# A megakernel's state-space stage: half of the output projection is issued one slot later, inside the chunk loop

## The chip, the cores and the metric

One core of a Trainium2 chip. The metric is the device time of one execution in microseconds, lower is better: before, the median of 3 runs is 2656.35 us (2655.91 to 2662.77).

## The reference

The program is a two-layer network on 4096 tokens of width 256. Cut to what matters here, the state-space mixer of the first layer:

```
proj = xn @ W_in.T + b_in                 # gate 2048 | hBC 2304 | dt 32
hBC  = silu(conv(hBC, 4 taps))            # h 2048 (32 heads x 64) | B 128 | C 128
dt   = softplus(dt + dt_bias);  A_cum = cumsum(A * dt) within a chunk of tokens
y    = (C B^T * exp(A_cum differences)) @ (h dt)      # inside a chunk
     + (C @ state) * exp(A_cum) + D * h               # from the state so far
g    = y * silu(gate)
g    = g * rsqrt(mean(g * g) + eps) * norm_w
out  = g @ W_out.T + b_out                            # 2048 -> 256
```

The other phases (layer norms, two routed expert layers, a second attention, joins) are not touched.

## The kernel before

`ssd_phase` computes this mixer. It takes the tokens in NB = 16 blocks of 256 (two tiles of 128, t = 0 and 1) and the 32 heads in NQ = 4 quarters of 8 heads, that is 4 chunks of 128 channels each (CQ = 4). A pair (block i, quarter q) is a unit of work, and `slots` (L630) runs a software pipeline of depth 2 over the 64 units: in slot n, `w` is unit n, `u` unit n-1 and `v` unit n-2, and each engine runs its `body(w, u, v)`. For `w` the tap projections (`project`) and the exponentials of decay rows are made, for `u` the gate projections, the transpositions, the parts from the state and inside the chunk, for `v` the rest of the output projection. Each engine is one instruction stream in program order, and semaphores with counts (`Events`) order them against each other; nothing is planned at run time.

A step s = 2q + t is a quarter and a tile. The parts that the argument touches:

- PE, chunk loop (c = 0 to 3): `project_gate` of chunk c into `gp` (one buffer, freed by ACT's `gate`), `project` of a tap chunk into `hp` where one is due (`fresh`: 2 of the 4 chunks in quarters 1 to 3 of `w`, all 4 in quarter 0), then `turn`, the transposition of chunk c of `hT` into `tr`. `tr` is one buffer: `turn` waits for the `keep` of the chunk before it on DVE (`turn_kept`).
- PE, behind the loop: `from_state(u,0)`, `project`, `update(u,0)`, `inside(u,0)`, `project`, `project_out(v,1)`, `from_state(u,1)`, `update(u,1)`, `inside(u,1)`, once a block `add_up`, and `project_out(u,0)`.
- `project_out` (L1068) adds 4 chunks x one 128x256 product (two instructions each in fp32) of gated channels `gT` into the accumulator `m_out`, which holds both tiles for a whole block. It waits for DVE's `gated`.
- DVE, in order: `mix(u,0)`, `mix(u,1)`, then for each chunk `keep` (L943, PSUM to `m_hdt`) and the three taps of `w` (L926); behind the loop taps, `grow(u,0)`, `finish(u,0)`, taps, `grow(u,1)`, `finish(u,1)` (L961 and L967). `mix` (L935) needs the exponentials of its step, `finish(u,1)` needs `inside(u,1)`.
- ACT: `silu`, `gate` and first taps (L828) in the loop; behind it `exps(w,0)` (L865, 8 heads), a first tap, `exps(w,1)`, a first tap, `square(u,0)`. Exp and Silu are in different tables, so there are two table loads a slot.
- SP, which issues the loads in order: two `m_ar` rows (L733, 512 KB each, one for each step of `w`, ring of 4), held by `diag.wait(s-3)`, and two `m_er` rows (L739), held by `off.wait(s-1)`, so by `from_state(u,0)` and `from_state(u,1)` of the same slot; twice a block token rows (L716) ahead of them. The source of `m_ar` has 4 rows for each head group, and each is repeated over 32 partitions:

```
src = acum_dram[ds(i * TB + t, 1), q].rearrange("a b h l -> (a b) (h l)")
sp.dma_start(ar[:, s % 4].rearrange("p h l -> p (h l)"),
             src.unsqueeze(1).to_broadcast([VB, VW, HQ * P])).then_inc(s_ar[s % 4], 16)
```

Of the kernel before, what the change touches and what calls it, by code (L numbers as in the profile page):

```python
# [32 lines left out]
CQ = CH // NQ  # L33
# [596 lines left out]
def slots(body):  # L630

    for n in range(NB * NQ + DEPTH):
        def at(lag):
            i, q = divmod(n - lag, NQ)
            return (i, q) if 0 <= i < NB else None
        body(at(0), at(1), at(2))


def ssd_phase(nc, sem, k, xpad, w_proj, w_out, bias, conv, d_col, dt, tabs, acum_dram, eacum_dram, ss, mo_dram,
# [9 lines left out]
    with ctx:  # L651
# [39 lines left out]
        outd, mok = ev("out_done", STEPS), ev("mo_kept", 1)  # L691
# [10 lines left out]
        def fresh(q):  # L702

            first = [0, 1] if q == 0 else []
            own = [conv_of(q * CQ + c) for c in range(CQ)]
            soon = first + own[:2]
            return soon + [None] * (4 - len(soon)), own[2:]

        with nc.Block() as block:
# [299 lines left out]
            @block.tensor  # L1009
            def _(pe):  # L1010
                mm = nc.tensor.matmul

                def project(i, n):
                    tapped.wait(pe, i, (n - 1) * OLD)
                    col = (CH + chunk_of(n)) * P
                    for kd in range(KD):
                        ins = mm(hp[n % 2][:, 0:PW], w_proj[:, kd, col:col + P], xpad[:, kd, ds(i * BLK, PW)],  # L1017
                                 start=kd == 0, stop=kd == KD - 1)
                    ins.then_inc(hproj.sem, 1)

                def project_gate(i, q, c):
                    cc = q * CQ + c
                    gkept.wait(pe, i, cc)
                    for kd in range(KD):
                        ins = mm(gp[:, 0:BLK], w_proj[:, kd, cc * P:(cc + 1) * P], xpad[:, kd, ds(i * BLK + OLD, BLK)],  # L1025
                                 start=kd == 0, stop=kd == KD - 1)
                    ins.then_inc(gproj.sem, 1)

                def turn(i, n):
                    turn_kept.wait(pe, i, n)  # L1030
                    silued.wait(pe, i, n // 2 + 1 if n >= 2 else 1)
                    for t in range(TB):
                        rows = slice(t * P, (t + 1) * P)
                        if n == 0:
                            ins = mm(tr[:, rows], hT[:, 0, rows], hT[:, 1, rows], start=True, stop=True)
                        else:
                            ins = nc.tensor.transpose(tr[:, rows], hT[:, 0 if n == 1 else n, rows], k["ident"][:])  # L1037
                    ins.then_inc(turned.sem, 1)

                def from_state(i, q, t):  # L1040
                    s = q * TB + t
                    scaled.wait(pe, i, s + 1)
                    grown.wait(pe, i, s)
                    y3d.wait(pe, i, s - 1)
                    for h in range(HQ):
                        hc, c = (q * HQ + h) * HP, h // 2
                        half = slice(h % 2 * HP, (h % 2 + 1) * HP)
                        ins = mm(yt[s % 2][half, c * P:(c + 1) * P], state[:, hc:hc + HP], er[:, t, h, :],  # L1048
                                 start=h < 2, stop=False, skip_group_check=True)
                    ins.then_inc(off.sem, 1)  # L1050

                def update(i, q, t):
                    s = q * TB + t
                    hddd.wait(pe, i, s + 1)
                    grown.wait(pe, i, s)
                    mm(up[:], btok[:, t, :], hdd[:, s % 2], start=True, stop=True).then_inc(upd.sem, 1)

                def inside(i, q, t):
                    s = q * TB + t
                    mixed.wait(pe, i, s + 1)  # L1060
                    for h in range(HQ):
                        c = h // 2
                        half = slice(h % 2 * HP, (h % 2 + 1) * HP)
                        ins = mm(yt[s % 2][half, c * P:(c + 1) * P], hdt[:, q % 2, t, h * HP:(h + 1) * HP], ar[:, s % 4, h, :],  # L1064
                                 start=False, stop=True, skip_group_check=True)
                    ins.then_inc(diag.sem, 1)

                def project_out(i, q, t):  # L1068
                    s = q * TB + t
                    gated.wait(pe, i, s + 1)  # L1070
                    if s == 0:
                        mok.wait(pe, i, 0)
                    for c in range(CQ):
                        cc = q * CQ + c
                        ins = mm(out_ps[:, t * D:(t + 1) * D], gT[:, q % 2 * CQ + c, t * P:(t + 1) * P], w_out[:, cc, :],  # L1075
                                 start=s == 0 and c == 0, stop=cc == CH - 1, skip_group_check=True)
                    ins.then_inc(outd.sem, 1)

                def add_up(i):
                    folded.wait(pe, i, 2 * TB)  # L1080
                    turn_kept.wait(pe, i + 1 if i + 1 < NB else i, 2 + CQ if i + 1 < NB else CC)
                    ss_kept.wait(pe, i, 0)
                    for t in range(TB):
                        ins = mm(tr[:, BLK + t:BLK + t + 1], sqf[:, t, :], k["ones"][:, 0:1], start=True, stop=True)
                    ins.then_inc(ss_done.sem, 1)

                def body(w, u, v):
                    soon, late = fresh(w[1]) if w else ([None] * 4, [])
                    if u and u[1] == 0:
                        turn(u[0], 0)  # L1090
                    for c in range(CQ):
                        if u:
                            project_gate(*u, c)
                            if u[1] == 0 and c == 0:
                                turn(u[0], 1)
                        if soon[c] is not None:
                            project(w[0], soon[c])
                        if u:
                            if u[1] == 1 and c == 0:
                                ss_kept.wait(pe, u[0], 0)  # L1100
                            turn(u[0], 2 + u[1] * CQ + c)
                    if u:
                        from_state(*u, 0)
                    if w:
                        project(w[0], late[0])
                    if u:
                        update(*u, 0)
                        inside(*u, 0)
                    if w:
                        project(w[0], late[1])  # L1110
                    if v:
                        project_out(*v, 1)
                    if u:
                        from_state(*u, 1)
                        update(*u, 1)
                        inside(*u, 1)
                    if v and v[1] == NQ - 1:
                        add_up(v[0])
                    if u:
                        project_out(*u, 0)  # L1120
                slots(body)


# [732 lines left out]
```

## Time and profile before

| | |
|---|---|
| median of 3 runs | 2656.35 us (2655.91 to 2662.77) |
| the profiled execution: its time, its span | 2658.72 us, 2657.0 us |
| mean granted clock of TensorE | 0.941 |
| PE, DVE, ACT, POOL busy | 84%, 59%, 44%, 51% |
| `m_out` matmuls (L1075) | 1024, 230.4 to 1507.7 us |

The profile is one execution; starts and durations are microseconds from the span's beginning. PE is the matmul side of TensorE, PEld its weight loads, DVE VectorE, ACT ScalarE, POOL GpSimd, SPq the instructions of SyncE's queue. Ends of matmuls are modelled, so the start of the next one tells more than the duration shown. A name such as `m_tr` is a tile of this stage.

### The profile page before, as it was taken

Reading aid. Unit: us, or ns where it says so; the run is one execution under the profiler, and the core shown is the slowest. Engines: PE = TensorE matmul, PEld = TensorE weight load, DVE = VectorE, ACT = ScalarE, POOL = GpSimd, SP = SyncE. Lnnn points to the kernel's source line nnn. Section 1 sums busy time; section 2 is a strip of 40 time slices with the busy share of each in tenths; the row PEclk is TensorE's granted clock in tenths of the full one; section 3 lists DMA queues with packets and bytes.
Section 4 is the critical chain, followed back from the end, with each engine's and each line's share of the span. In section 5 each row is a group of like instructions: output and inputs, shape, how many; then the busy total and the mean of one; then the engine's idle time right before and its main releaser. Section 6 shows DMA issues by size and latency. Waiting matters only on the chain. (4 is left out here: it accounts for less than half of the span.)

```text
span 2657.0 us, 39897 instructions
## 1 busy us (share of the span) xinstructions
PE 2238.7 (84%) x12164; PEld 1558.5 (59%) x12164; DVE 1566.7 (59%) x3410; ACT 1170.5 (44%) x2636; POOL 1364.9 (51%) x1300
## 2 busy tenths in 40 slices
PE   4027999999999999999999869996867879999992
PEld 2015777667767676767766547774442556666661
DVE  3777777777777777777777535554955442222223
ACT  2025766667677676767667312221022431111110
POOL 0303666676666666666666536664626613333320
PEclk9568999999999999999999989998988989999996
DMA  8632344444344443434444255555730025111115
GB/s 293 234 77 99 129 132 136 132 136 138 131 137 131 139 138 124 142 132 133 139 136 132 90 158 148 149 150 167 225 111 3 2 65 182 47 46 46 46 38 199
DMA packets 188938, 331.61 MB, mean 125 GB/s; under 512 B 52416, under 2 KB 124480, under 8 KB 188480
## 3 DMA queue, kind: packets, MB, share of 16 engines
q1 hardware_dynamic: 151984, 242.68, 29.4%
q0 software_dynamic: 22016, 54.79, 6.1%
q10 hardware_dynamic: 14736, 31.61, 3.2%
q8 instruction: 108, 1.77, 0.3%
q14 instruction: 94, 0.77, 0.1%
HBM read 245.02 MB, written 83.85 MB: 124 GB/s over the span
## 5 line engine op out<-in xcount | busy, mean ns | idle before, releaser
L926 DVE SCALAR_TENSOR_TENSOR m_cv<-m_hp,conv,m_cv 128x256 f32<-128x256 f32 x864 | 416.1, 482 | 280.1 <-ACT m_cv L828 261.2
L1300 PE MATMUL e_u<-wup,e_xgT 128*128 x1152 | 424.7, 502 | 8.3 <-DVE e_xgT L1258 5.4
L755 POOL TENSOR_TENSOR m_er<-m_er,m_cT 128x1024 f32<-128x1024 f32 x128 | 301.5, 2355 | 147.9 <-DVE m_ar L935 147.9
L865 ACT ACTIVATE m_ar<-m_ar,m_ta 128x128 f32<-128x128 f32 x1024 | 313.1, 388 | 112.5 <-DMA m_ar<-acum_rows_dram 111.7
L1017 PE MATMUL m_hp<-xnT,wpj 128*128 128x259 f32 x1152 | 316.1, 397 | 30.3 <-PEq L144 25.6
L1242 ACT ACTIVATE e_sil<-e_u 128x128 f32<-128x128 f32 (+1 forms) x216 | 83.0, 384 | 582.4 <-PE e_u L1300 582.4
L1300 PEld LDWEIGHTS e_u<-wup,e_xgT 128*128 128x128 f32 x1152 | 204.9, 193 | 141.2 <-issue 129.6
L1025 PE MATMUL m_gp<-xnT,wpj 128*128 128x256 f32 x1024 | 268.0, 384 | 3.0 <-ACT m_gT L846 2.8
L1017 PEld LDWEIGHTS m_hp<-xnT,wpj 128*128 128x128 f32 x1152 | 206.8, 191 | 83.5 <-issue 44.8
L1075 PE MATMUL m_out<-wo,m_gT 128*128 128x256 f32 x1024 | 248.4, 385 | 0.2 <-DVE m_gT L967 0.2
L1317 PE MATMUL e_d<-wdn,e_hidT 128*128 x864 | 223.4, 381 | 1.0 <-DVE e_y L1271 1.0
L762 POOL TENSOR_TENSOR m_hdd<-m_hdt,m_tb 128x512 f32<-128x512 f32 x128 | 130.7, 1041 | 176.6 <-DVE m_hdt L943 176.6
L846 ACT ACTIVATE m_gT<-m_gp,bias 128x256 f32<-128x256 f32 x256 | 121.4, 474 | 209.5 <-PE m_gp L1025 209.1
L1219 POOL DMA_INDIRECT y_rows<-e_y,e_tab x72 | 70.7, 982 | 269.5 <-DVE e_y L1271 267.8
L1075 PEld LDWEIGHTS m_out<-wo,m_gT 128*128 128x128 f32 x1024 | 188.9, 189 | 32.9 <-issue 8.6
L1264 DVE SCALAR_TENSOR_TENSOR e_hid<-e_sil,e_tab,e_u 128x512 f32<-128x512 f32 x72 | 53.8, 747 | 256.1 <-ACT e_sil L1242 256.1
L1219 POOL DMA_INDIRECT y_rows<-e_y,e_target x144 | 140.5, 976 | 106.9 <-DVE e_y L1271 105.6
L1025 PEld LDWEIGHTS m_gp<-xnT,wpj 128*128 128x128 f32 x1024 | 179.7, 192 | 23.1 <-ACT m_gT L846 6.1
L828 ACT ACTIVATE m_cv<-m_hp,m_bsum,conv 128x256 f32<-128x256 f32 x288 | 159.9, 555 | 58.8 <-PE m_hp L1017 58.8
L771 POOL TENSOR_TENSOR m_state<-m_state,m_tb 128x512 f32<-128x512 f32 x128 | 140.0, 1094 | 59.1 <-PE m_yt L1048 59.1
L1064 PEld LDWEIGHTS m_yt<-m_ar,m_hdt 128*64 128x64 f32 x2048 | 109.2, 136 | 97.5 <-issue 97.5
L1037 PE MATMUL m_tr<-ident,m_hT 128*128 128x128 f32 x544 | 113.7, 291 | 61.2 <-DVE m_hdt L943 60.0
(244 smaller groups left out, 3955.1 us busy)
## 6 DMA issues: line engine op xcount, KB each, us to landing
m_ar<-acum_rows_dram SPq DMA_DIRECT2D x128, 512.0 KB
m_er<-eacum_rows_dram SPq DMA_DIRECT2D x128, 512.0 KB, 6.0
rows_by_slot<-blank_rows ACTq DMA_DIRECT2D x1, 18576.0 KB, 80.3
e_xg<-rows_by_slot SPq DMA_DIRECT2D x144, 129.0 KB, 2.3
m_xrow<-xn_rows SPq DMA_DIRECT2D x32, 512.0 KB, 4.9
j_yg<-y_rows SPq DMA_DIRECT2D x32, 512.0 KB, 4.1
xn_rows<-n_xn SPq DMA_DIRECT2D x16, 512.0 KB, 8.2
wup<-in_w SPq DMA_DIRECT2D x8, 1024.0 KB, 5.5
```

Source lines behind the costliest of these rows:

```text
L755: g.tensor_tensor(er[:, t], er[:, t], middle(cT[:, t * P:(t + 1) * P], HQ), ALU.mult).then_inc(scaled.sem, 1)
L762: g.tensor_tensor(hdd[:, s % 2].rearrange("p (h c) -> p h c", c=HP), hdt[:, q % 2, t].rearrange("p (h c) -> p h c", c=HP), bcast(tb[:, t, ...
L771: g.tensor_tensor(sv, sv, bcast(tb[:, t, 1, q * HQ:(q + 1) * HQ], HP), ALU.mult).then_inc(aged.sem, 1)
L828: a(cv[:, n % 6, :], hp[n % 2][:, OLD:PW], ACT.Identity, bias=bsum[:, c:c + 1], scale=conv[:, c, OLD:TAPS]).then_inc(heva.sem, 1)
L865: ins = a(row, row, ACT.Exp, bias=ta[:, t, q * HQ + h:q * HQ + h + 1])
L926: v_.scalar_tensor_tensor(o, hp[n % 2][:, j:j + BLK], conv[:, c, j:j + 1], o, ALU.mult, ALU.add).then_inc(tapped.sem, 1)
L1017: ins = mm(hp[n % 2][:, 0:PW], w_proj[:, kd, col:col + P], xpad[:, kd, ds(i * BLK, PW)], start=kd == 0, stop=kd == KD - 1)
L1025: ins = mm(gp[:, 0:BLK], w_proj[:, kd, cc * P:(cc + 1) * P], xpad[:, kd, ds(i * BLK + OLD, BLK)], start=kd == 0, stop=kd == KD - 1)
L1075: ins = mm(out_ps[:, t * D:(t + 1) * D], gT[:, q % 2 * CQ + c, t * P:(t + 1) * P], w_out[:, cc, :], start=s == 0 and c == 0, stop=cc == CH ...
L1219: pool.indirect_dma_start(y_dram, bass.IndirectOffsetOnAxis(row_of(n), 0), y[:, n % YR, :], None).then_inc(s_y[n % YR], 16)
L1300: ins = nc.tensor.matmul(u_ps[a.slot(2)][b][:, 0:width], xgT[:, a.slot(2), c, :], wup[:, c, ds(e * (2 * f) + b * width, width)], start=c = ...
L1317: ins = nc.tensor.matmul(d_ps[d.slot(2)][:, 0:D], hidT[:, d.slot(2), c * P:(c + 1) * P], wdown[:, ds(e * (FC * D) + c * D, D)], start=c == ...
```

## The change

The call of `project_out(u,0)` at the end of a slot goes. The same work is issued in the next slot, where the unit is called `v`, in two parts of two chunks each: in the chunk loop at c = 2 (chunks 0 and 1) and at c = 3 (chunks 2 and 3), behind the `project` of that c and ahead of its `turn`. The counts of waits and increments stay: the wait for `mok` stands at the first part of step 0, the increment of `out_done` at the last part.

```diff
-                def project_out(i, q, t):
+                def project_out(i, q, t, chunks=range(CQ)):
                     s = q * TB + t
                     gated.wait(pe, i, s + 1)
-                    if s == 0:
+                    if s == 0 and chunks[0] == 0:
                         mok.wait(pe, i, 0)
-                    for c in range(CQ):
+                    for c in chunks:
                         cc = q * CQ + c
                         ins = mm(out_ps[:, t * D:(t + 1) * D], gT[:, q % 2 * CQ + c, t * P:(t + 1) * P], w_out[:, cc, :],
                                  start=s == 0 and c == 0, stop=cc == CH - 1, skip_group_check=True)
-                    ins.then_inc(outd.sem, 1)
+                    if chunks[-1] == CQ - 1:
+                        ins.then_inc(outd.sem, 1)
...
                         if soon[c] is not None:
                             project(w[0], soon[c])
+                        if v and c >= CQ // 2:
+                            project_out(*v, 0, range(CQ)[c * 2 - CQ:c * 2 - CQ + 2])
                         if u:
                             if u[1] == 1 and c == 0:
                                 ss_kept.wait(pe, u[0], 0)
...
                     if v and v[1] == NQ - 1:
                         add_up(v[0])
-                    if u:
-                        project_out(*u, 0)
                 slots(body)
```

## Rows read from the trace of the kernel before

**Rows 1.** The page's busy times: engine, us (share of the span), instructions.

```profile
PE 2238.7 (84%) x12164; PEld 1558.5 (59%) x12164; DVE 1566.7 (59%) x3410; ACT 1170.5 (44%) x2636; POOL 1364.9 (51%) x1300
```

**Rows 2.** Windows, four slots and their block: length, PE, PEld, DVE, ACT, POOL, clock, DMA.

```profile
901.66:921.48 19.82, 18.54 (x126) 13.48 (x125) 13.51 (x30) 13.02 (x30) 13.67 (x10) 1.00 0.49 145
921.48:942.66 21.18, 20.13 (x135) 15.08 (x133) 17.96 (x41) 15.82 (x34) 14.63 (x11) 1.00 0.33 116
942.66:963.31 20.65, 19.44 (x132) 14.04 (x131) 14.78 (x34) 13.41 (x32) 15.52 (x14) 1.00 0.45 140
963.31:982.71 19.40, 19.17 (x129) 14.17 (x130) 13.64 (x30) 14.46 (x33) 11.01 (x9) 1.00 0.43 142
901.66:982.71 81.05, 77.29 (x516) 56.78 (x516) 59.88 (x132) 56.71 (x126) 54.83 (x43) 1.00 0.42 135
```

**Rows 3.** Waits, 270 to 1450: total us, times, longest us.

```profile
DVE m_cv L926 <- ACT m_cv L828: 252.9, 101, 4.1
ACT m_ar L865 <- DMA m_ar<-acum_rows_dram: 99.9, 45, 3.8
PE m_tr L1037 <- DVE m_hdt L943: 49.8, 102, 1.7
```

**Rows 4.** Timeline of PE: start, duration, engine, line, operation, idle before.

```profile
907.64 0.44 PE L1037 MATMUL m_tr<-ident,m_hT 128*128 128x128 f32 x2 [0.36 <-DVE m_hdt L943]
...
907.92 1.03 PE L1025 MATMUL m_gp<-xnT,wpj 128*128 128x256 f32 x4
...
911.17 0.44 PE L1037 MATMUL m_tr<-ident,m_hT 128*128 128x128 f32 x2 [0.46 <-DVE m_hdt L943]
...
920.39 1.09 PE L1064 MATMUL m_yt<-m_ar,m_hdt 128*64 128x128 f32 x16
...
921.42 1.99 PE L1075 MATMUL m_out<-wo,m_gT 128*128 128x256 f32 x8
...
923.25 1.03 PE L1025 MATMUL m_gp<-xnT,wpj 128*128 128x256 f32 x4
...
924.11 1.04 PE L1017 MATMUL m_hp<-xnT,wpj 128*128 128x259 f32 x4
...
928.03 0.44 PE L1037 MATMUL m_tr<-ident,m_hT 128*128 128x128 f32 x2 [0.92 <-DVE m_hdt L943]
...
932.40 0.38 PE L1037 MATMUL m_tr<-ident,m_hT 128*128 128x128 f32 x2
...
941.57 1.09 PE L1064 MATMUL m_yt<-m_ar,m_hdt 128*64 128x128 f32 x16
...
972.26 0.44 PE L1037 MATMUL m_tr<-ident,m_hT 128*128 128x128 f32 x2
...
981.49 1.09 PE L1064 MATMUL m_yt<-m_ar,m_hdt 128*64 128x128 f32 x16
```

**Rows 5.** Timeline of the other queues in the same block.

```profile
901.16 1.08 SPq L733 DMA_DIRECT2D m_ar<-acum_rows_dram  x2
...
918.46 2.45 ACT L865 ACTIVATE m_ar<-m_ar,m_ta 128x128 f32<-128x128 f32 x8 [3.03 <-DMA m_ar<-acum_rows_dram]
...
921.39 1.52 DVE L926 SCALAR_TENSOR_TENSOR m_cv<-m_hp,conv,m_cv 128x256 f32<-128x256 f32 x3 [2.10 <-ACT m_cv L828]
...
923.43 1.12 DVE L961 SCALAR_TENSOR_TENSOR m_y<-m_hT,dcol,m_yt 128x128 f32<-128x128 f32 x4
...
927.56 0.42 DVE L943 TENSOR_TENSOR m_hdt<-m_tr,dt 128x256 f32<-128x256 f32 x1
...
959.27 2.45 ACT L865 ACTIVATE m_ar<-m_ar,m_ta 128x128 f32<-128x128 f32 x8 [2.01 <-DMA m_ar<-acum_rows_dram]
...
968.27 0.41 DVE L943 TENSOR_TENSOR m_hdt<-m_tr,dt 128x256 f32<-128x256 f32 x1
```

**Rows 6.** Windows of the DMA: its share stands ahead of GB/s.

```profile
907.50:912.50 5.00, 3.94 (x30) 2.75 (x30) 3.90 (x10) 3.11 (x5) 2.55 (x2) 1.00 0.26 101
919.10:920.40 1.30, 1.30 (x9) 0.37 (x6) 0.19 (x1) 1.30 (x6) 0.90 (x1) 1.00 0.00 0
```

## The prediction

> **What bounds the kernel now.** I read the page's busy table first: PE is busy 84% of the span [rows 1]. Then the chain that ended last, which holds only the closing stage and says nothing of the edited one, so I went to the state-space stage by windows. One block there is four slots, 81.05 us long, with PE busy 77.29 us of it and the granted clock at 1.00 [rows 2]: 3.8 us a block are idle. The list of waits says where: PE stands 49.8 us, 102 times, ahead of a transposition for DVE's `m_hdt` [rows 3]. That is the hole which the edit fills. But the same list has two waits upstream of it: DVE 252.9 us for ACT's `m_cv`, and ACT 99.9 us for the landing of the `m_ar` rows, 45 times. So the question is whether PE or that transfer sets the beat.
>
> I call the four slots A (901.66 to 921.48, u's quarter 2), B (921.48 to 942.66, quarter 3, with four tap projections in its loop instead of two), C (942.66 to 963.31, quarter 0) and D (to 982.58 by the last `inside`, quarter 1) [rows 2, 4]. T is the end of `inside(u,1)`, where SP's `diag` wait for the second `m_ar` load of the next slot is released. Followed forwards from the T that opens A, in [rows 4, 5]:
>
> 1. SP issues the loads at 901.16 to 902.24, the second one held for T = 901.66. ACT sits 3.03 us idle and starts the exponentials of step 1 at 918.46, when they land: 16.8 us after T.
> 2. Exponentials, last tap on ACT, taps on DVE (921.39), `grow`, `finish(u,1)` (923.43), `mix` twice, `keep(0)` (927.56, ends 927.98): 9.5 us in which ACT or DVE hands on directly. PE's transposition of chunk 1 waits for that and starts at 928.03.
> 3. From there PE runs to T = 942.66, the end of B: 14.7 us from `keep(0)`.
> 4. In C again: ACT waits 2.01 us, lands at 959.27, 16.6 us after T; `keep(0)` of D ends at 968.68, 9.4 us on; T of D is 982.58, 13.9 us on.
>
> The sum 16.8+9.5+14.7+16.6+9.4+13.9 is 80.9 us, and every link but PE's own ends in a wait or a hand-over. The loop through the transfer is two slots long, goes round twice a block, and it is closed: PE's idle time is its shadow. A direct loop also exists: T, `finish`, `mix`, `keep(0)`. From 923.43 to 927.98 that is 4.55 us, 4.7 with the hand-over; it then takes the same 13.9 us of PE, 18.6 in all, so it has slack now.
>
> Why is the landing so late? With only the pair moving, the 16 DMA engines are busy 0.26 on average (907.5 to 912.5), about four of them, and 0.00 at 919.1 to 920.4 once all is down [rows 6]. The queue drains in every slot, so this is latency in series and not saturation: it keeps its distance to T whatever PE does. The Trainium skill (DMA: Bandwidth & Descriptors, "Why a DMA increments its semaphore by 16 and not by 1") says that a transfer is spread over as many engines as divide the slowest dimension of both sides; the source's is 4, and by that rule the trace's 0.26 agrees.
>
> **The change, part by part.**
>
> *Removed at the slot's end.* Eight matmuls of `project_out(u,0)`. From the first of them (921.42) to the next gate matmul (923.25) is 1.83 us [rows 4]. The next slot's loop starts that much earlier against T. This shortens neither step 1, 2 nor 3, since all are counted from T or from `keep(0)`. Its worth lies between 0 and 1.83 us a slot, the latter where PE itself is late for chunk 1; only in D is it, by 0.5 us (`keep(0)` is done at 968.68), and there DVE's own pace behind `keep(0)` had taken that back already. In A, B, C, D it buys nothing but a longer wait of PE ahead of the transposition of chunk 1 (and, briefly, of chunk 0, for the silu behind ACT's table load). The order of SP's and POOL's queues is untouched; the edit issues no DMA. The `gated` wait is long met by then (it was met half a slot ago), so the two parts wait for nothing. The gate's wait for `out_done` concerns the quarter before, whose last part still stands mid-slot: nothing is late.
>
> *Added inside the loop.* Two parts of four matmuls, 0.92 us each, ahead of the transpositions of chunks 2 and 3. With two tap projections (A, C, D) PE now needs, from one transposition to the next, the gate's four matmuls only. In A the transpositions of chunks 1 and 3 start at 907.64 and 911.17 [rows 4], 3.53 us for two rounds that DVE paces (`keep`, three taps). PE's own need in a round is 0.28 for the transposition (907.64 to 907.92), 0.86 for the gate (923.25 to 924.11) and now 0.92: 2.06 us. Two rounds become 4.12 instead of 3.53. The holes take 1.24 of the 1.83 us, and 0.6 us is added behind `keep(0)`. Bounds: 0 (if the holes hold all) and 0.9 (if only the displayed idle of 0.46 in each round is filled). I take 0.6, since starts say more than modelled ends.
>
> In B the loop has a tap projection in each of these rounds and no such hole: the transposition of chunk 3 starts at 932.40, 4.37 us after that of chunk 1, without a wait [rows 4]. All 1.83 us are added behind `keep(0)`. Bounds: 1.3 (if a hidden hand-over absorbs one half's hole) and 1.9; I take 1.8. DVE's taps wait in B on projections that come after the first part; `finish(u,1)` of B then starts at T itself instead of 0.4 us later, which helps C alone.
>
> **The sum.** In the two-slot loop, B costs 1.8 and D 0.6: 2.4 us a block, 83.3 instead of 80.9. The other parity (A and C) takes on 1.2, but it is not the tighter: C's T follows from B's directly. The direct loop becomes 4.7+14.5 = 19.2 in A and D, 4.7+16.5 = 21.2 in B and 20.85 in C (20.65+0.6-0.4), 80.45 in all: still below 83.3. Fifteen blocks have a full B (the sixteenth ends without new projections): 15 x 2.4 = 36 us. Bounds from the terms: 15 x (0+1.3) = 20 and 15 x (0.9+1.9) = 42. The profiled execution took 2658.7 us (span 2657.0); it becomes 2695, and as it stands 2.4 us above the median of the runs, the forecast is 2656.35 + 36 = 2692 us, with its own range 2676 to 2698. If the cover of both parts were gone, D too would cost the whole 1.83, 0.9 to 1.2 more a block.
>
> **The rivals.**
>
> *Faster by a little: the transfer lets go.* If the landings came earlier in the new order, the direct loop alone would set the beat: 80.45 against 81.05, 15 x 0.6 = 9 us less, 2647. For it: from T on PE is 1.83 us earlier, and the traffic of `m_er` meets the pair at another moment. Against it: 45 waits of ACT on that landing, and links 1 and 4 give 16.8 and 16.6 in slots that differ. The Trainium skill (the same page, "Anatomy of one DMA") fits 2.0 us plus the bytes over 436 GB/s to a transfer: an estimate of 4.4 us for the two loads of 512 KB; by that fit the landing would never be waited for, and this rival would hold. The trace has 16.8, and the measurement decides. Chance 0.13.
>
> *Faster by much: the holes are simply filled.* If PE were the bound and all its idle time of 3.76 us a block went, it would be 15 x 3.76 = 56 us less, 2600. For it: PE is the busiest engine. Against it: `keep(0)` does not come a moment earlier through the edit. Chance 0.05.
>
> *No change: time only moves.* The added 2.4 us of the loop would have to be won back, say by an earlier `m_er` issue or by slots that now run at the direct loop part of the time: 2656, give or take 8. For it: in D the transposition of chunk 1 started 0.5 us after `keep(0)` was ready (968.68 against a PE that came late), so the loops are close to one another. Chance 0.09.
>
> *Slower by more: the clock.* PE's single wait ahead of chunk 1 grows from 0.4 to some 1 to 2.5 us. If the granted clock of 1.00 [rows 2] fell to the lower of its two levels (1.2 of 2.4 GHz) in a twentieth of the stage's some 1250 us, that work would take twice as long, 62 us on top: 2754. Against it: the longest wait of this kind already is 1.7 us [rows 3] and the clock held. Chance 0.05.
>
> **How the numbers follow.** The forecast has 0.68. About 0.3% (8 us) is what a measurement of this kernel can tell from no change. Faster: 0.13+0.05 = 0.18. Same: 0.09. Slower: 0.68+0.05 = 0.73. The range goes down past the first rival to 2643, and up past the upper sum to 2705.
>
> **What would show it.** Block length 83.3 us, B 22 to 23 us. ACT's wait for `m_ar` still there, its exponentials 16 to 17 us after T. PE idle ahead of a transposition only at chunks 0 and 1, and in total larger than 49.8 us; those of chunks 1 to 3 4.1 us apart in A and 6.2 in B. Wrong I am if the landing comes under 15 us after T, if `keep(0)` stands earlier than 9.4 us behind it, or if B's loop absorbs a half.

## The result: 1.4% slower, 2695.9 us

The changed kernel takes 2695.94 us (median of 6 runs, 2693.78 to 2698.74) against 2657.43 us of the kernel before in the same rounds: a ratio of 1.0141 (95% interval 1.0127 to 1.0154), 38.5 us more. Forecast were 36 us more. In a second measurement of the same kernel (below) it took 2690.29 against 2655.33, 1.0132 (1.0115 to 1.0149), 35 us more.

The profiled execution took 2687.28 us (span 2685.6), 28.6 us more than the one of before. First the windows of one block after the change, in the columns of [rows 2]: slots A, B, C, D and the block.

```profile
335.00:355.00 20.00, 18.31 (x127) 13.61 (x125) 14.22 (x31) 13.45 (x31) 13.78 (x11) 1.00 0.48 145
355.00:377.10 22.10, 20.19 (x134) 14.98 (x132) 18.11 (x40) 15.59 (x34) 14.29 (x11) 1.00 0.30 110
377.10:397.80 20.70, 19.07 (x133) 14.23 (x131) 14.81 (x33) 13.02 (x31) 15.22 (x14) 1.00 0.44 142
397.80:417.20 19.40, 18.90 (x131) 14.06 (x129) 13.54 (x30) 14.24 (x33) 11.16 (x9) 1.00 0.40 134
335.00:417.20 82.20, 76.46 (x517) 56.88 (x515) 60.68 (x132) 56.31 (x126) 54.46 (x43) 1.00 0.41 132
```

PE works no more than before (76.5 of 82.2 us, [rows 2] 77.3 of 81.05); it stands more. The waits of the stage, 270 to 1450 us, in the form of [rows 3]:

```profile
DVE m_cv L926 <- ACT m_cv L828: 223.2, 97, 3.9
ACT m_ar L865 <- DMA m_ar<-acum_rows_dram: 102.0, 45, 3.6
DVE m_hdt L943 <- PE m_tr L1037: 62.3, 72, 2.2
PE m_tr L1037 <- DVE m_hdt L943: 54.4, 49, 1.8
```

ACT waits for the `m_ar` landings as before (102.0 us in 45 waits, before 99.9 in 45). PE's waits for `m_hdt` are half as many, and their sum has not shrunk: 54.4 us instead of 49.8. The reader sees there what the edit did in A: the short holes ahead of chunks 2 and 3 are filled, and one long wait ahead of chunk 1 has taken their place; B gets the long wait too, and had no such hole to fill. And behind `keep(0)` it is now DVE that waits for PE's transpositions: 62.3 us, where it was 22.8 before:

```profile
DVE m_hdt L943 <- PE m_tr L1037: 22.8, 43, 0.5
```

The same links as in [rows 4, 5], from the timeline of this block:

```profile
340.79 0.44 PE L1037 MATMUL m_tr<-ident,m_hT 128*128 128x128 f32 x2 [1.69 <-DVE m_hdt L943]
...
344.75 0.38 PE L1037 MATMUL m_tr<-ident,m_hT 128*128 128x128 f32 x2
...
351.23 2.45 ACT L865 ACTIVATE m_ar<-m_ar,m_ta 128x128 f32<-128x128 f32 x8 [2.46 <-DMA m_ar<-acum_rows_dram]
...
360.32 0.42 DVE L943 TENSOR_TENSOR m_hdt<-m_tr,dt 128x256 f32<-128x256 f32 x1
...
360.80 0.44 PE L1037 MATMUL m_tr<-ident,m_hT 128*128 128x128 f32 x2 [1.79 <-DVE m_hdt L943]
...
366.89 0.38 PE L1037 MATMUL m_tr<-ident,m_hT 128*128 128x128 f32 x2
...
376.06 1.09 PE L1064 MATMUL m_yt<-m_ar,m_hdt 128*64 128x128 f32 x16
...
393.51 2.45 ACT L865 ACTIVATE m_ar<-m_ar,m_ta 128x128 f32<-128x128 f32 x8 [1.92 <-DMA m_ar<-acum_rows_dram]
...
402.52 0.41 DVE L943 TENSOR_TENSOR m_hdt<-m_tr,dt 128x256 f32<-128x256 f32 x1
...
402.99 0.44 PE L1037 MATMUL m_tr<-ident,m_hT 128*128 128x128 f32 x2
...
406.94 0.38 PE L1037 MATMUL m_tr<-ident,m_hT 128*128 128x128 f32 x2
...
416.11 1.09 PE L1064 MATMUL m_yt<-m_ar,m_hdt 128*64 128x128 f32 x16
```

From T = 335.0: landing 16.2 us later, `keep(0)` of B 9.5 after that, T of B (377.15) 16.4 after that, landing 16.4, `keep(0)` of D 9.4, T of D (417.2) 14.3. The sum is 82.2 us; before it was 80.9, as 16.8+9.5+14.7+16.6+9.4+13.9. The two links in which PE works behind `keep(0)` grew by 1.7 and 0.4 us; the landings of A and C lie 16.0 to 17.4 us behind T before and 15.5 to 17.6 us after, with the same mean within 0.2 us. Over 15 blocks, by the first and the last `add_up`, in the kernel before and then in the changed one:

```profile
L1084 PE MATMUL m_tr<-ones,m_sqf x64: 250/250/271, 317.9 to 1509.8; 128*128 128x1 f32 x64
```

```profile
L1085 PE MATMUL m_tr<-ones,m_sqf x64: 250/250/271, 315.6 to 1540.2; 128*128 128x1 f32 x64
```

That is 1191.9 against 1224.6 us, 2.2 us more a block.

### The profile page after: what moved, and what is told of

The parts are those of the page before. It is cut to its first block and busy times, and to the rows that moved or that the text cites. A ratio compares the mean times of both kernels' runs of the same rounds, so it can differ in the third digit from the quotient of the medians.

```text
span 2685.6 us, 39897 instructions
## 1 busy us (share of the span) xinstructions
PE 2230.8 (83%) x12164; PEld 1561.4 (58%) x12164; DVE 1579.3 (59%) x3410; ACT 1166.0 (43%) x2636; POOL 1358.5 (51%) x1300
## 5 line engine op out<-in xcount | busy, mean ns | idle before, releaser
L1025 PE MATMUL m_gp<-xnT,wpj 128*128 128x256 f32 x1024 | 273.7, 389 | 0.3 <-ACT m_gT L846 0.3
L1075 PEld LDWEIGHTS m_out<-wo,m_gT 128*128 128x128 f32 x1024 | 194.6, 190 | 28.9 <-DVE m_gT L967 0.6
L771 POOL TENSOR_TENSOR m_state<-m_state,m_tb 128x512 f32<-128x512 f32 x128 | 133.2, 1041 | 58.6 <-PE m_yt L1048 58.6
```

Source lines behind the costliest of these rows:

```text
L771: g.tensor_tensor(sv, sv, bcast(tb[:, t, 1, q * HQ:(q + 1) * HQ], HP), ALU.mult).then_inc(aged.sem, 1)
```

## The experiments

**1 and 2: the landing taken out.** Each `m_ar` load became four loads of 32 partitions, one for each source row, in the changed kernel and in the one before (ACT's wait counts four times 16):

```diff
-sp.dma_start(ar[:, s % 4]..., src.unsqueeze(1).to_broadcast([VB, VW, HQ * P])).then_inc(s_ar[s % 4], 16)
+for b in range(VB):
+    sp.dma_start(ar[b * VW:(b + 1) * VW, s % 4].rearrange("p h l -> p (h l)"),
+                 src[b:b + 1].rearrange("a n -> (a n)").partition_broadcast(VW)).then_inc(s_ar[s % 4], 16)
```

> The changed kernel, with each `m_ar` load of 128 partitions written as four loads of 32 partitions (one for each of its source rows; same bytes, same buffers). If the loop through the landing of `m_ar` sets the beat, the rows land within some 6 us of T instead of 16 to 17, ACT's wait for them goes, and only the direct loop is left: 80.5 us a block against 82.9, 15 blocks, 36 us less, about 2660. If the change costs because PE's loop has simply become longer, the landing is of no account and the time stays at 2696.

> The kernel before with the same four loads in place of one. If the landing loop sets the beat: what is left is PE's own way to chunk 1, 5.7 us from T, and 13.9 (14.7 in B) behind it: 19.6, 20.4, 20.65, 19.6, 80.25 a block against 80.7, 7 to 10 us less, about 2648. If PE is the bound in any case: 2656. Together with the changed kernel: the difference of 38 us between the two orders shrinks to about 12 or less if the landing causes it, and stays at 38 if not.

Measured: 2634.66 us with the changed order (0.9931 of before, 0.9915 to 0.9948), 2606.98 with the order of before (0.9823, 0.9807 to 0.9839). Both orders had been held by the landing: against the kernel before in the same rounds the changed order goes from 1.0141 to 0.9931, some 56 us, and the other gains 46. ACT's waits for `m_ar` are gone from both lists. What the four loads do is seen in a window of the changed order just behind a T: the share of the 16 engines is 1.08, 279 GB/s, where the pair of single loads kept 0.26 of them at 101 GB/s [rows 6].

```profile
610.00:614.00 4.00, 3.28 (x17) 2.54 (x17) 3.47 (x7) 1.97 (x5) 1.86 (x3) 1.00 1.08 279
```

By the rule of the Trainium skill that the prediction cites (DMA: Bandwidth & Descriptors, "Why a DMA increments its semaphore by 16 and not by 1"), a transfer with 32 as the slowest dimension of both sides uses 16 engines; the share of 1.08 agrees.

But the orders still differ by 28 us, where 12 or less was expected if the landing caused the difference and 38 if not. By that test most of the difference does not depend on the landing. The blocks, first of the changed order, then of the order before, both with four loads (B, C, D, A, block):

```profile
746.20:767.20 21.00, 20.09 (x132) 14.97 (x132) 16.96 (x37) 14.57 (x33) 13.21 (x11) 1.00 0.39 111
767.20:787.90 20.70, 19.08 (x131) 14.29 (x132) 14.91 (x34) 13.20 (x31) 15.17 (x14) 1.00 0.55 149
787.90:807.20 19.30, 18.82 (x129) 13.98 (x129) 14.55 (x31) 15.28 (x33) 11.66 (x9) 1.00 0.46 128
807.20:826.00 18.80, 18.14 (x127) 13.67 (x125) 14.13 (x30) 13.24 (x31) 13.24 (x11) 1.00 0.53 157
746.20:826.00 79.80, 76.12 (x515) 56.91 (x515) 60.55 (x131) 56.28 (x126) 53.28 (x43) 1.00 0.48 136
```

```profile
735.30:754.90 19.60, 19.60 (x133) 15.20 (x133) 16.40 (x38) 14.31 (x33) 13.32 (x11) 1.00 0.43 119
754.90:775.60 20.70, 19.48 (x133) 14.08 (x131) 15.14 (x34) 13.90 (x32) 15.55 (x14) 1.00 0.57 151
775.60:794.60 19.00, 18.65 (x129) 14.10 (x130) 14.10 (x31) 14.63 (x32) 11.72 (x9) 1.00 0.45 129
794.60:813.20 18.60, 18.35 (x125) 13.53 (x125) 13.84 (x31) 13.54 (x31) 13.42 (x11) 1.00 0.57 159
735.30:813.20 77.90, 76.08 (x515) 56.90 (x515) 59.48 (x132) 56.38 (x126) 54.01 (x43) 1.00 0.50 140
```

The changed order is where the direct loop was forecast: 79.8 us against 80.45, B 21.0 against 21.2, D 19.3 and A 18.8 against 19.2. The order of before is not at the 80.25 of the expectation but at 77.9. Slot A of it shows which term was wrong; its T are 794.56 and 813.22:

```profile
798.91 0.42 DVE L944 TENSOR_TENSOR m_hdt<-m_tr,dt 128x256 f32<-128x256 f32 x1
...
800.02 0.38 PE L1038 MATMUL m_tr<-ident,m_hT 128*128 128x128 f32 x2
```

T follows the end of `keep(0)` (799.33) by 13.9 us, as in the kernel before. But the expectation put 5.7 us ahead of these 13.9, PE's way from T to the transposition of chunk 1 (here 5.5 us, 800.02), and that is not what they count from: `keep(0)` ends 4.8 us behind T, and DVE, busy with taps until 800.7, loses nothing by PE's coming 0.7 us after it. So A goes at the direct loop of the prediction (T, `finish`, `mix`, `keep(0)`; 18.6 us forecast, 18.7 measured), C at the 20.7 us it had before, and only in B is PE itself the limit, busy 19.60 of 19.60 us. With the landing out, the changed order loses 1.4 us in B, 0.3 in D, and a tenth or two in A.

**3: all slots but B.** `if v and c >= CQ // 2` got `and not (w and w[1] == 0)`, and the call at the slot's end stayed for slot A, whose products are those that would fall into B.

> The change in slots A, C and D alone; for slot B (the one with four tap projections in its loop) the products are issued at the end of the slot before, as in the kernel before. By the sum of the prediction: B's 1.8 us a block goes, D's 0.6 stays, 15 x 0.6 = 9 us above before, 2666. If the cost were the same in every slot, a quarter of it would go: 2686.

Measured 2664.73 against 2653.42: 1.0043 (1.0026 to 1.006), 11 us, forecast 9 for D. A cost spread evenly would have left three quarters of it, 27.

**5: B alone**, the complement.

> The complement of the third experiment: the products are moved into the next slot's loop for slot B alone, and stay at the slot's end for the three other slots. By the sum of the prediction B takes 1.8 us a block behind `keep(0)` and nothing hides it: 15 x 1.8 = 27 us above before, 2680. The two halves of the change then add up to it: 27 + 11 = 38. If B's part were no more than a quarter of the whole, 10 us above, 2663.

Measured 2683.77 against 2655.33: 1.01 (1.0078 to 1.0121), 28 us, forecast 27. Its profile has four stretches of the kind that experiment 8 looks at, three of them in B, so a part of the 28 is the clock. The two halves add to some 40 us, the whole was 35 and 38.5: the cost is about additive, and B is the larger part, over two thirds of it.

**4: the same products ahead of chunk 1.** `c < CQ // 2` instead of `c >= CQ // 2`, parts `range(CQ)[c * 2:c * 2 + 2]`.

> The same products moved to the next slot's loop in all slots, but to c = 0 and c = 1, so that all of them stand ahead of the transposition of chunk 1 (the one that waits for the first `keep`), instead of behind it. If only work behind `keep(0)` costs, PE reaches that transposition as late as before and the time is that of before, 2657, within 4. If it is the move into the loop that costs (order of `m_out`, more switching between products), it stays near 2690.

Measured 2658.38 against 2653.42: 1.0019 (1.0007 to 1.0031), 5 us, at the edge of the 4 that were allowed. A part of it is seen in slot C, which is 21.1 us long instead of 20.65:

```profile
540.35 0.68 PE L1035 MATMUL m_tr<-m_hT 128*128 128x128 f32 x4 [1.25 <-ACT m_hT L839]
```

PE waits there 1.25 us for a silu ahead of C's first transposition, where the product at the slot's end had covered that time, and comes to chunk 1 later than before. So the move into the loop costs 5 us or less; standing behind `keep(0)` costs the other 30 to 34 us.

**6: holes filled from behind.** The order of before, with `project_out(v,1)` split: chunks 0 and 1 go, one each, ahead of the transpositions of chunks 2 and 3; the other two stay.

```diff
+                        if u and v and w and w[1] and c >= CQ // 2:
+                            project_out(*v, 1, [c - CQ // 2])
...
-                        project_out(*v, 1)
+                        project_out(*v, 1, range(CQ // 2, CQ) if u and w and w[1] else range(CQ))
```

> The kernel before, with project_out(u,0) left at the slot's end, and two of the four chunks of the other half, project_out(v,1), taken from their place behind the loop and put one each ahead of the transpositions of chunks 2 and 3, in slots A, C and D. Here the work comes from behind `keep(0)` and goes into holes behind `keep(0)`: a chunk is 0.46 us and the hole 0.62. If the landing loop (B and D) sets the beat, D alone counts: 0.92 us a block, 15 x 0.9 = 14 us less, 2640. If filling holes does nothing or the move into the loop itself costs, it is 2653 or more. If PE were the bound, all three slots would give 0.92: 41 us less, 2612.

Measured 2642.37 against 2655.33: 0.9951 (0.9935 to 0.9968), 13 us less, 14 expected for D alone. That the two numbers meet is in part luck. In the profiled execution (2644.89 us, 13.8 less than that of before) only 6.4 us lie between the first and the last `add_up`, 0.4 us a block of the 0.9 forecast; 6 more lie behind the last one, where the edit changes nothing:

```profile
L1085 PE MATMUL m_tr<-ones,m_sqf x64: 250/250/271, 316.6 to 1502.1; 128*128 128x1 f32 x64
```

The direction is shown. The same kind of hole, filled with work that stood *behind* `keep(0)` already, gives time; filled with work from ahead of it, it takes time.

**7: both together.** Experiment 6 on top of experiment 2.

> The same on top of the four loads for each `m_ar` row set. With them only slot C has a wait ahead of transpositions left (20.65 us a slot in that profile, A 18.66, D 18.98, B 19.64 without one). C's holes take two chunks: 0.9 us a block, 15 x 0.9 = 14 us below 2607, 2593. In A and D PE has no hole and the order makes no difference. If C is not paced by `keep` either, it stays at 2607.

Measured 2606.06 us, 0.9816 (0.9799 to 0.9832): the same as experiment 2 (2606.98). The expectation failed. B, C, D and A of its profile:

```profile
733.80:754.60 20.80, 20.14 (x135) 15.10 (x133) 17.58 (x41) 15.70 (x34) 14.35 (x11) 1.00 0.40 114
754.60:774.50 19.90, 19.51 (x133) 14.03 (x131) 15.12 (x34) 13.35 (x32) 14.84 (x14) 1.00 0.50 141
774.50:793.50 19.00, 18.89 (x131) 13.93 (x129) 13.96 (x32) 14.90 (x33) 12.36 (x10) 1.00 0.46 146
793.50:811.70 18.20, 18.16 (x127) 13.77 (x125) 13.61 (x28) 12.37 (x30) 12.64 (x10) 1.00 0.56 163
```

C gave its 0.8 us and A 0.4, and B took 1.2 back. The end of A and the first `keep` of B show why; here they are in this kernel and, in the next fence, in experiment 2:

```profile
731.85 1.04 POOL L772 TENSOR_TENSOR m_state<-m_state,m_tb 128x512 f32<-128x512 f32 x1
731.87 1.57 DVE L968 TENSOR_TENSOR m_gT<-m_gT,m_y 128x512 f32<-128x512 f32 x1
...
735.38 1.12 DVE L962 SCALAR_TENSOR_TENSOR m_y<-m_hT,dcol,m_yt 128x128 f32<-128x128 f32 x4
...
739.51 0.42 DVE L944 TENSOR_TENSOR m_hdt<-m_tr,dt 128x256 f32<-128x256 f32 x1
```

```profile
732.84 0.69 DVE L968 TENSOR_TENSOR m_gT<-m_gT,m_y 128x512 f32<-128x512 f32 x1
...
733.30 1.13 POOL L772 TENSOR_TENSOR m_state<-m_state,m_tb 128x512 f32<-128x512 f32 x1 [0.75 <-PE m_yt L1049]
...
735.47 1.12 DVE L962 SCALAR_TENSOR_TENSOR m_y<-m_hT,dcol,m_yt 128x128 f32<-128x128 f32 x4
...
739.61 0.42 DVE L944 TENSOR_TENSOR m_hdt<-m_tr,dt 128x256 f32<-128x256 f32 x1
```

`finish(u,1)` of A starts 1.6 us after T (733.8) in this kernel and 0.2 us after it (735.3) in experiment 2, because DVE is still in its queue of taps and `grow`; from 728.8 to this `keep` it never waits. And DVE has become slower there: its product of `finish(u,0)` (L968) takes 1.57 us instead of 0.69 in this slot of all 15 blocks. POOL's `age` (L772) starts some 0.02 us ahead of it in each of them, and 0.45 us behind it in experiment 2. No run takes the two apart; if the 0.88 us are owed to that meeting, they are an estimated 13 us over 15 blocks, nearly the 14 that were expected. As it stands, experiments 2 and 7 are equally fast, 1.8% under the kernel before, and the hole-filling adds nothing to the four loads.

**8: the changed kernel again.**

> The changed kernel as it is, for a second profile of it. In the first one a single stretch of 3.4 us in slot B ran at a granted clock of 0.5, behind a wait of 1.79 us ahead of chunk 1's transposition, and that slot took 25.05 us instead of some 22.5; the timed runs lie 8 us above that execution. If such stretches make the difference, an execution near 2696 shows three or four more of them; if there are none and it is as long, the difference is elsewhere, in the landings.

Measured 2690.29 us; its profiled execution took 2691.88. It has four stretches at a granted clock of 0.5 inside the stage, all in slots B; these slots are 23.6, 24.3, 25.7 and 24.2 us long, the other B from 463 us on 21.0 to 23.0. The third, as windows (whole slot, and inside the stretch) and as PE's timeline:

```profile
1184.70:1210.40 25.70, 22.11 (x132) 16.06 (x132) 18.92 (x41) 17.48 (x38) 14.63 (x11) 0.93 0.26 92
1194.00:1197.00 3.00, 3.00 (x8) 2.34 (x8) 1.44 (x4) 0.75 (x2) 0.43 (x1) 0.50 0.24 97
```

```profile
1188.30 0.41 PE L1037 MATMUL m_tr<-ident,m_hT 128*128 128x128 f32 x2 [1.67 <-ACT m_hT L839]
...
1192.37 0.44 PE L1037 MATMUL m_tr<-ident,m_hT 128*128 128x128 f32 x2 [1.79 <-DVE m_hdt L943]
...
1193.80 1.99 PE L1017 MATMUL m_hp<-xnT,wpj 128*128 128x259 f32 x4
1195.58 1.91 PE L1075 MATMUL m_out<-wo,m_gT 128*128 128x256 f32 x4
```

PE had waited 1.67 us for a silu ahead of chunk 0 and 1.79 us ahead of chunk 1; then the clock stood at the lower of its levels (1.2 of 2.4 GHz), and a projection that takes 1.04 us took 1.99. The cost of a stretch is 1.7 us, by two B slots whose `keep(0)` ends equally late (6.2 and 6.3 us after T): the one at 1018.7 us is 24.3 us long with a stretch, the one at 523.4 us 22.7 without. That is some 7 us in this execution. The profile of before has no such stretch between 270 and 1500 us. The experiment bears out that the stretches occur and cost; that they alone separate one execution from the other stays open, since this execution has three more of them than the first profile and is only 4.6 us longer.

**The leg from `keep(0)` to T, in all profiles.** One number goes through all of these runs: the time from the end of a slot's first `keep` to its T. In us, means over the slots at a granted clock of 1.00 from the first `add_up` to the last; nearly all slots of a kind agree within 0.1 us:

| kernel | A, C, D | B |
|---|---|---|
| before | 13.9 | 14.7 |
| changed (both profiles) | 14.3 | 16.4 |
| 1: changed, four loads | 14.3 | 16.4 |
| 2: before, four loads | 13.9 | 14.9 |
| 3: all slots but B | 14.3 | 14.7 |
| 4: ahead of chunk 1 | 13.9, C 14.4 | 14.7 |
| 5: B alone | 13.9 | 16.4 |
| 6: holes filled from behind | 13.2 | 14.7 |
| 7: the same, four loads | 13.2, A 13.3 | 14.7 |

The leg does not know of the landing. It belongs to both loops, the one through the landing and the direct one. With the landing, B and D count, 1.7 and 0.4 us; without it every slot does, 2.6 us a block (before rounding), of which 0.7 are won back because `keep(0)` comes a little earlier. The rest, 15 x 1.9 = 28 us, is what stays when the landing is out.

## Why the prediction was right, point by point

- *The bound.* Right for the kernel before: the loop through the landing of `m_ar`. Experiments 1 and 2 show it: with the landing early, 56 and 46 us went. Two readings around it were loose. The prediction calls the landing latency and not saturation. Of all 16 engines that is so, but the four that carry the pair are busy all the time: 0.26 of 16 is 4.2 engines, 0.25 of 16 from 916 to 918 us, just ahead of the landing, are 4.0, and the 1.05 MB of the pair at the 101 GB/s of [rows 6] are an estimated 10.4 of the 16.8 us. And the cost of the change is owed to the landing only in which slots count: experiment 1 against 2 still has 28 us of it. What causes it is the longer leg behind `keep(0)`.
- *B costs 1.8 us.* Measured 1.7 in the link (16.4 against 14.7), 28 us in experiment 5 against 27, a part of which is the clock.
- *D costs 0.6 us.* Mis-sized: from the transposition of chunk 1 to that of chunk 3 it takes 3.95 us in D after the change (402.99 to 406.94), and A's is 3.96, not 4.12. I had added the 0.28 us of a transposition that starts from a halt to both rounds, where only the first does (the other takes 0.22), and 0.92 us for a part that takes 0.86. The link grew by 0.4. Experiment 3 gives 11 us for the three slots without B, where 15 x 0.4 are 6; 9 of them lie between the first and the last `add_up` of its profile (315.9 and 1516.9).
- *The sum.* 2.4 us a block forecast, 2.2 measured by `add_up`, of which the links give 2.1, 31 us over 15 blocks. Low-clock stretches add an estimated 2 us in the first profile and 7 in the second, which the sum did not have. So that 36 came out as 35 and 38.5 is in part luck: a term a little too large met a cost that was missing. The profiled execution was 28.6 us longer and the median of the runs 38.5; what makes up the other 10 no profile shows.
- *The clock as a rival* was put as all or nothing, with 62 us. It came as single stretches that cost some 1.7 us each: the mechanism was in the list, its size was not.
- *The direct loop.* Right in size for the changed order (79.8 against 80.45) and for slot A of the order before (18.7 in experiment 2, forecast 18.6). The step that failed is one of the expectation of experiment 2: it put PE's way to chunk 1, 5.7 us, ahead of the 13.9 that count from `keep(0)`, and so came to 80.25 a block where 77.9 was measured. It had no effect on the forecast; it made that expectation too timid by some 36 us.
- *Faster by a little, the transfer lets go:* excluded. ACT's 45 waits for the landing stayed, and it came 16.5 us after T in A and C on average, before 16.6. The fit that the prediction takes from the Trainium skill there (DMA: Bandwidth & Descriptors, "Anatomy of one DMA") is given for transfers issued by GpSimd; these are issued by SP and use four engines, and the 16.8 us measured decide.
- *No change, time only moves:* excluded by 35 and 38.5 us, with intervals of 3 to 4 us.
- *Faster by much, holes filled:* excluded by the result. Its premise, PE as the bound, is true of slot B once the landing is gone, and there too the change costs 28 us a run in all.

## What to carry to other kernels

Here a hole in the busiest engine was worth filling only with work that already stood behind the event which ends the hole's chain, and with four loads not even with that: ask of each moved instruction on which side of the tightest hand-over it stood and on which side it lands. Follow that hand-over back through all queues, over more than one iteration, before believing that the busiest engine is the bound; here it ended in a load that used a quarter of the DMA engines, and splitting that load by its source rows was worth more than any order of matmuls. And check what the next loop is before adding two gains together.

## What the runs showed of the hardware

The granted clock fell to its lower level behind waits of PE of 1.70 to 1.79 us ahead of chunk 1 (in the slot shown with one of 1.67 us some 4 us before it): in four B slots of the second profile and in one of the first. In other B slots with a wait of 1.79 us it did not, and not in the one at 769.5 us of the first profile either, with waits of 1.59 and 1.79 us.

Eight loads of 128 KB, issued one behind another by SP in 3.7 to 4.9 us as a rule, kept the 16 engines at 1.08 and 279 GB/s, and ACT never waited for them. Two of 512 KB, issued in 1.1 to 2.2 us, kept them at 0.26 and 101 GB/s and let ACT start 16 to 17 us after T.

A DVE product of two SBUF tiles (L968) took 1.57 us instead of 0.69 in the 15 slots in which a POOL product started 0.02 us ahead of it (experiment 7).
